# A GNN kernel: the sender rows of the first twelve steps of the joint pass gathered in two earlier sections, into a buffer of their own

## The edit

In the first section DVE copies the sender indices of nine steps out of the loaded pairs, PE transposes them, DVE writes them as integers to `idx_e`, and POOL issues 36 gathers (nine steps of four) into a new buffer `ahead`. The sum over the partitions that POOL has to make for DVE now stands after the fourth of them. In the tables' section POOL issues 12 more (three steps of four) after its seven window gathers. In the joint pass POOL starts at step 12, and does not wait before step 20; DVE and ACT read the sender rows of steps 0 to 11 from `ahead`, and both wait at the head of the pass until all 48 gathers have landed. A loop that gathers again is added for unsorted edges, and is passed over here.

```diff
--- before.py
+++ after.py
@@ -137,6 +137,10 @@
         ztile = sb("ztile", [P, 4 * P])
         picks = ExitStack()
         pick = sb_in(picks)("pick", [NB // 4, 4, NX])
+        FIRST, MORE = 9, 3
+        AHEAD = FIRST + MORE
+        ahead = sb_in(picks)("ahead", [P, 4 * AHEAD, D])
+        ahead_in = outer.enter_context(nc.semaphore("ahead_in"))
         listed = ExitStack()
         sb = sb_in(listed)
         ext = sb("ext", [P, NB + 2, 2], I32)
@@ -157,6 +161,9 @@
             sb = sb_in(ctx)
             ps = ctx.enter_context(nc.psum_tensor("ps_start", [P, NT], F32))
             ps_hist = ctx.enter_context(nc.psum_tensor("ps_hist", [G7 * HI, G7, LO], F32))
+            ps_idx = ctx.enter_context(nc.psum_tensor("ps_idx", [P, 4, FIRST], F32))
+            raw_e = sb("raw_e", [FIRST, 4, P])
+            idx_e = sb("idx_e", [P, FIRST, 4], I32)
             ramp_i = sb("ramp_i", [P, NT], I32)
             ramp = sb("ramp", [P, NT])
             dsts = sb("dsts", [P, NB], I32)
@@ -201,6 +208,9 @@
             ti = sb("ti", [1, 2])
             ti2 = sb("ti2", [1, 2], I32)
 
+            c_raw_e = sem("c_raw_e")
+            c_idx_p = sem("c_idx_p")
+            c_idx_e = sem("c_idx_e")
             c_in = sem("c_in")
             c_const = sem("c_const")
             c_ch = sem("c_ch")
@@ -231,8 +241,14 @@
                     pool.wait_ge(c_const, 4)
                     nc.gpsimd.affine_select(out=ident[:, :], in_=ident[:, :], compare_op=ALU.not_equal, fill=1.0,
                                             base=0, pattern=[[-1, P]], channel_multiplier=1).then_inc(c_const, 1)
-                    pool.wait_ge(c_down, 1)
-                    nc.gpsimd.partition_all_reduce(down[:, 1:2], down[:, 0:1], P, RADD).then_inc(c_down, 1)
+                    pool.wait_ge(c_idx_e, 1)
+                    for n in range(4 * FIRST):
+                        if n == 4:
+                            pool.wait_ge(c_down, 1)
+                            nc.gpsimd.partition_all_reduce(down[:, 1:2], down[:, 0:1], P, RADD).then_inc(c_down, 1)
+                        nc.gpsimd.indirect_dma_start(
+                            out=ahead[:, n, :], out_offset=None, in_=x[:, :],
+                            in_offset=bass.IndirectOffsetOnAxis(ap=idx_e[:, n // 4, n % 4:n % 4 + 1], axis=0)).then_inc(ahead_in, 16)
 
                 @block.sync
                 def _(sp):
@@ -272,6 +288,12 @@
                     hist_out = ps_hist[:, :, :].rearrange("p g l -> p (g l)")
                     nc.tensor.matmul(hist_out, *zeros7, start=True, stop=False)
                     for quarter in range(4):
+                        if quarter == 2:
+                            pe.wait_ge(c_raw_e, 1)
+                            pe.wait_ge(c_const, 8)
+                            for t in range(4):
+                                ins = nc.tensor.transpose(ps_idx[:, t, :], raw_e[:, t, :], ident[0:FIRST, 0:FIRST])
+                            ins.then_inc(c_idx_p, 1)
                         pe.wait_ge(c_hot, quarter + 1)
                         for c in range(NB // 4 * quarter, NB // 4 * (quarter + 1), G7):
                             nc.tensor.matmul(hist_out, is_hi[:, c:c + G7, :].rearrange("p g h -> p (g h)"),
@@ -307,6 +329,12 @@
                     link(nc.vector.scalar_tensor_tensor(lof[:, :], hif[:, :], -float(LO), bidf[:, :], ALU.mult, ALU.add))
 
                     for quarter in range(4):
+                        if quarter == 2:
+                            dve.wait_ge(c_raw, 16)
+                            nc.vector.tensor_copy(raw_e[:, :, :], raw[0:FIRST, :, :, 0]).then_inc(c_raw_e, 1)
+                        if quarter == 3:
+                            dve.wait_ge(c_idx_p, 1)
+                            nc.vector.tensor_copy(idx_e[:, :, :].rearrange("p c t -> p t c"), ps_idx[:, :, :]).then_inc(c_idx_e, 1)
                         n = NB // 4
                         cs = slice(n * quarter, n * quarter + n)
                         for hot, part_of, width in ((is_hi, hif, HI), (is_lo, lof, LO)):
@@ -423,6 +451,10 @@
             pr1 = sb("pr1", [P, 2], I32)
             er1 = sb("er1", [P, DE])
             et1 = sb("et1", [DE, P])
+            again = sb("again", [P, D])
+            g_pl = sem("g_pl")
+            g_again = sem("g_again")
+            g_put = sem("g_put")
             psE = ctx.enter_context(nc.psum_tensor("psEs", [DE, P], F32))
             g_in = sem("g_in")
             g_row = sem("g_row")
@@ -519,6 +551,16 @@
                                 out=edge_s[:, :], out_offset=bass.IndirectOffsetOnAxis(ap=pl1[:, 0:1], axis=0),
                                 in_=er1[:, :], in_offset=None).then_inc(g_sc, 16)
                             held(pool, g_sc, 32 * i + 32)
+                        pool.wait_ge(ahead_in, 64 * FIRST)
+                        with pool.Fori(0, 4 * FIRST) as i:
+                            pool.dma_start(pr1[:, :], srcdst_s[bass.ds(P * i, P), :]).then_inc(g_pl, 16)
+                            held(pool, g_pl, 16 * i + 16)
+                            nc.gpsimd.indirect_dma_start(
+                                out=again[:, :], out_offset=None, in_=x[:, :],
+                                in_offset=bass.IndirectOffsetOnAxis(ap=pr1[:, 0:1], axis=0)).then_inc(g_again, 16)
+                            held(pool, g_again, 16 * i + 16)
+                            nc.gpsimd.tensor_copy(ahead[:, bass.ds(i, 1), :].rearrange("p o d -> p (o d)"), again[:, :]).then_inc(g_put, 1)
+                            held(pool, g_put, i + 1)
                         pool.sem_inc(passed, 1)
 
             with nc.Block() as block:
@@ -612,6 +654,11 @@
                         nc.gpsimd.indirect_dma_start(
                             out=win[:, g, :], out_offset=None, in_=dst_flat.rearrange("e o -> (e o)").rearrange("(o e) -> o e", o=1),
                             in_offset=bass.IndirectOffsetOnAxis(ap=slot7[:, 0, g:g + 1], axis=1)).then_inc(t_win, 16)
+                    pool.wait_ge(t_last, 1)
+                    for n in range(4 * FIRST, 4 * AHEAD):
+                        nc.gpsimd.indirect_dma_start(
+                            out=ahead[:, n, :], out_offset=None, in_=x[:, :],
+                            in_offset=bass.IndirectOffsetOnAxis(ap=idx_t[:, n // 4, n % 4, 0:1], axis=0)).then_inc(ahead_in, 16)
 
                 @block.sync
                 def _(sp):
@@ -788,6 +835,14 @@
                 loc_g = local_rows[0:NB].rearrange("(g k) e -> g (k e)", k=4)
                 ITER, REST = NB // 32, 2
 
+                def is_ahead(g):
+
+                    return isinstance(g, int) and g < AHEAD
+
+                def edge_rows_of(g, r, j):
+
+                    return ahead[:, 4 * g + j, :] if is_ahead(g) else xx[r][:, 4 + j, :]
+
                 with nc.Block() as block:
                     @block.sync
                     def _(sp):
@@ -811,8 +866,9 @@
 
                     @block.gpsimd
                     def _(pool):
-                        for g in range(NQ):
-                            past(pool, normed, g - 7)
+                        for g in range(AHEAD, NQ):
+                            if g >= AHEAD + 8:
+                                pool.wait_ge(normed, g - 7)
                             for j in range(4):
                                 nc.gpsimd.indirect_dma_start(
                                     out=xx[g % 8][:, 4 + j, :], out_offset=None, in_=x[:, :],
@@ -820,6 +876,7 @@
 
                     @block.scalar
                     def _(act):
+                        act.wait_ge(ahead_in, 64 * AHEAD)
                         act.wait_ge(w_ps, 1)
                         nc.scalar.copy(WT[:, :], psB[0][:, :]).then_inc(w_sb, 1)
                         act.wait_ge(w_zero, 5)
@@ -842,7 +899,8 @@
                                 past(act, turned, 2 * (g4 - 7))
                                 past(act, h_st[r4], 16 * (turn4 - 1))
                                 for j in range(8):
-                                    ins = nc.scalar.activation(hh[r4][:, j, :], xx[r4][:, j, :], ACT.Relu, bias=nmr[q][:, j:j + 1],
+                                    row = xx[r4][:, j, :] if j < 4 else edge_rows_of(g4, r4, j - 4)
+                                    ins = nc.scalar.activation(hh[r4][:, j, :], row, ACT.Relu, bias=nmr[q][:, j:j + 1],
                                                                scale=rstd[q][:, j:j + 1])
                                 ins.then_inc(normed, 1)
                             if live(5):
@@ -858,6 +916,8 @@
                         nc.vector.memset(wa1z[:, :], 0.0).then_inc(w_zero, 1)
                         for q in range(4):
                             nc.vector.memset(s2z[q][:, :, :], 0.0).then_inc(w_zero, 1)
+
+                        dve.wait_ge(ahead_in, 64 * AHEAD)
 
                         def emit(i, r, live):
                             g1, r1, turn1 = before(i, r, 1, 8)
@@ -872,10 +932,12 @@
                             if live(1):
```

(6 more changed lines are left out.)

## The computation

```python
def reference(x, src, dst, edge_attr_64, ...):
    # x 50000 x 128, src and dst 50000 (sorted by dst), edge_attr_64 50000 x 64, all f32 / int32
    h = jnp.maximum(_layernorm(x), 0.0)
    x = x + _L0_gnn_ref(h, W, a, (src, dst))      # attention over the edges
    h = jnp.maximum(_layernorm(x), 0.0)
    x = x + _L1_gnn_ref(h, edge_attr_64, ..., src, dst)   # edge MLP, mean by dst, node MLP, LayerNorm
    return x

def _L0_gnn_ref(x, W, a, edge_index):
    h = x @ W
    src, dst = edge_index
    s1, s2 = h @ a[:128, 0], h @ a[128:, 0]
    e = jax.nn.leaky_relu(s1[src] + s2[dst], negative_slope=0.2)
    msgs = jax.nn.softmax(e)[:, None] * h[src]
    return jax.ops.segment_sum(msgs, dst, num_segments=50000)
```

## The kernel as it stood

| | us |
|---|---|
| time, median of 3 runs (lowest to highest) | 2933.44 (2932.5 to 2941.38) |
| the profiled execution, its own time | 2930.81 |
| its span | 2929.3 |
| POOL busy in the span | 1686.0 (58%) |
| ACT busy in the span | 1120.3 (38%) |
| POOL's 392 gathers of the joint pass, first to last start | 110.3 to 605.5 |

### One profiled run, no edit

One profiled execution on the slowest core, in us unless ns is written; L12 is line 12 of the kernel. 1 busy time (PEld: TensorE's weight loads), 2 busy tenths in 40 slices (PEclk: granted clock), 3 DMA queues, 4 the chain that ended last, 5 costly groups with the idle time before them and its releaser, 6 DMA issues. The chain is left out here.

```text
span 2929.3 us, 60409 instructions
## 1 busy us (share of the span) xinstructions
PE 2452.8 (84%) x13912; PEld 1830.2 (62%) x13912; DVE 1625.4 (55%) x6197; ACT 1120.3 (38%) x2563; POOL 1686.0 (58%) x1779
## 2 busy tenths in 40 slices
PE   1288888888658888887999999999765999999996
PEld 1166666678548788874555555555454777777774
DVE  6566666644756666661222222222264688888886
ACT  0277777740004455551222222222100455555554
POOL 0477777730323742227777777777433466666666
PEclk6588988885559999998999999999855999999998
DMA  9377777753559999995555555555355666666664
GB/s 370 110 209 206 207 210 211 205 155 108 171 151 296 339 333 318 316 302 145 150 158 151 157 150 157 152 156 152 108 173 152 188 200 199 202 203 198 200 198 132
DMA packets 675828, 578.29 MB, mean 197 GB/s; under 512 B 69279, under 2 KB 540745, under 8 KB 675716
## 3 DMA queue, kind: packets, MB, share of 16 engines
q1 hardware_dynamic: 530916, 341.46, 40.8%
q0 software_dynamic: 51648, 115.25, 14.0%
q10 hardware_dynamic: 93152, 120.16, 11.5%
HBM read 372.57 MB, written 204.03 MB: 197 GB/s over the span
## 5 line engine op out<-in xcount | busy, mean ns | idle before, releaser
L1572 POOL DMA_INDIRECT got<-part,idx_h x596 | 582.8, 978 | 181.5 <-issue 181.5
L817 POOL DMA_INDIRECT xx<-in_x,idx_t x392 | 377.0, 962 | 139.8 <-issue 118.3
L1651 DVE TENSOR_TENSOR mb<-psM,b2B 128x512 f32<-128x512 f32 x98 | 67.8, 691 | 540.4 <-PE psM L1609 540.4
L1400 POOL DMA_INDIRECT dst<-part,idx_h x188 | 178.2, 948 | 274.9 <-ACT ho L1435 164.2
L845 ACT ACTIVATE hh<-xx,nmr,rstd 128x128 f32<-128x128 f32 x784 | 311.0, 479 | 0.0
L1631 ACT ACTIVATE G<-psH,b1c 128x512 f32<-128x512 f32 x196 | 124.0, 683 | 432.0 <-PE psH L1603 432.0
L1806 ACT ACTIVATE z<-v,nmr,rstd 128x128 f32<-128x128 f32 x392 | 161.5, 482 | 281.8 <-DVE nmr L1833 281.8
L1248 PE MATMUL psAf<-ohf,rowsf 128*128 128x128 f32 x704 | 168.5, 416 | 102.8 <-DMA rowsf<-m_rows 46.3
L878 DVE BATCH_NORM_STATS2 stat<-xx 128x6 f32<-128x128 f32 x784 | 160.5, 277 | 164.0 <-issue 124.6
L1740 POOL TENSOR_TENSOR y<-z,gammaB 128x512 f32<-128x512 f32 x98 | 124.7, 1273 | 213.1 <-DVE o L1844 142.0
L1609 PEld LDWEIGHTS psM<-W2s,G 128*128 128x128 f32 x1568 | 182.3, 192 | 73.5 <-issue 73.5
(11 more groups left out here) (275 smaller groups left out, 5329.1 us busy)
## 6 DMA issues: line engine op xcount, KB each, us to landing
pt<-part SPq DMA_DIRECT2D x196, 256.0 KB
part<-ztile ACTq DMA_DIRECT2D x7, 3584.0 KB, 26.4
xx<-in_x SPq DMA_DIRECT2D x98, 256.0 KB
db<-local_rows SPq DMA_DIRECT2D x98, 256.0 KB
h_rows<-hh SPq DMA_DIRECT2D x98, 256.0 KB, 2.9
rows<-h_rows SPq DMA_DIRECT2D x392, 64.0 KB
x<-in_x SPq DMA_DIRECT2D x98, 256.0 KB
x1b<-xo ACTq DMA_DIRECT2D x98, 256.0 KB
```

The lines of the kernel that those rows point to most:

```text
L817: nc.gpsimd.indirect_dma_start(out=xx[g % 8][:, 4 + j, :], out_offset=None, in_=x[:, :], in_offset=bass.IndirectOffsetOnAxis(ap=idx_t[:, g ...
L1400: nc.gpsimd.indirect_dma_start(out=tile[:, :], out_offset=None, in_=h1[:, :], in_offset=bass.IndirectOffsetOnAxis(ap=idx_h[:, g, j, 1:2], ...
L1572: nc.gpsimd.indirect_dma_start(out=got[g % 3][:, c, j, :], out_offset=None, in_=h1[:, :], in_offset=bass.IndirectOffsetOnAxis(ap=idx_h[:, ...
```

## Timing with the edit

Run time went down by 0.93%.

| | before | changed |
|---|---|---|
| time, median of 4 runs each | 2935.09 us | 2905.3 us |
| lowest to highest | 2932.5 to 2941.38 | 2903.47 to 2913.35 |
| span of the profiled execution | 2929.3 us | 2903.9 us |

The ratio of changed to before is 0.9907, with a 95% interval of 0.9885 to 0.9928: by this ratio the kernel became faster by about 27 us (0.93% of 2935); the medians differ by 29.8 us.

The account below looks back on a forecast made before the run. The prediction took POOL's gather pace to bound the joint pass: 464 us against 497, about 33 us saved, less 8 us charged for a longer first section, giving 2908 us, between 2897 and 2928.

Parts of the forecast that it names:

- The cause: Joint pass: POOL sets the pace at 5.07 us per step of four gathers; 48 gathers taken from it are 61 us.
- The stall at the start: Joint pass: POOL fills the eight-buffer ring in 40 us, then waits until step 12 is normalized at about 69 us.
- the pace of the other engines with rows in store: Joint pass: PE, ACT and DVE need 4.1 us a step at most, estimated 4.5 us with waits on one another.
- The late start: First section: may grow through queue competition, about 6 us, and DVE's two copies, 1 us; charged 8 us.
- the fill leave the queues at 67 us: First section: the zero fill holds the DMA queues until about 67 us, competing with 2.4 MB of gathered rows.
- The sum: Whole kernel: about 33 us saved in the joint pass, against 8 us charged for the first section; forecast 2908 us.
- The feared case: First section: early gathers at half pace under saturated queues end it 40 us later, kernel 2940 us; chance of slower 0.07.

## Afterwards

### Why the prediction was right, and where its terms were off

The forecast was 2908 us (2897 to 2928) and the measurement 2905.3 us. The cause that it named is the one that the runs show. Two of its terms were too small, on opposite sides.

**The cause.** The joint pass ends when POOL has issued its last gather, and the change takes 48 of 392 gathers out of it. The pass, from its first gather to its last, took 495.3 us before and 455.5 us after. With the early gathers kept and 48 gathers put back on POOL late in the pass it took 515.5 us, and the kernel 2959.4 us, by its ratio to the kernel before 57 us more than the changed kernel: each gather on POOL costs its 1.25 us to the last one. With 12 gathers moved instead of 48 the pass took 480.1 us, 15.2 less than before, and the kernel 14 us less. So a gather's 0.94 to 0.96 us and the 0.30 us behind it set the length of the pass, and not the other engines (PE busy 81%, ACT 74%, DVE 70% before).

**The stall at the start, right as a mechanism, too large.** The forecast said that POOL, with a ring of eight steps, fills it in 40 us and must then wait until step 12 is normalized, about 69 us into the pass. That stall is there: 22.0 us of idle time that ACT's normalization ends. But step 12 was done 62.0 us into the pass, though the first normalization began at 12.4 us instead of the 11 forecast. The term that was off is the pace of the other engines with rows in store, forecast as 4.5 us a step: the twelve steps from the first normalization at 135.24 us to that of step 12 at 181.66 took 3.87 us each, which is ACT's own work (it was busy 34.2 of 35 us there). The 4.5 us were an estimate, PE's 4.1 us with waits added, and neither part held while rows were in store: ACT hardly waited, and PE, whose granted clock was 1.00 in this stretch (the 2.4 GHz level) instead of 0.90 in the mean, was busy 34.0 of 35 us, 3.8 us a step. So the pass saved 39.8 us instead of 33.

**The late start, too small.** The forecast charged 8 us for the first section and had POOL end just ahead of DVE, at 68 us. The pass began 12.6 us later. DVE's chain accounts for 3.9 us of it (its last instruction ended at 73.4 instead of 69.5 us). The other 8.7 us, by difference, come from the early gathers, which hold the section open until the last one has landed, at 81.6 us. POOL ended at 80.0 us and not at 68 mainly for two pauses that no row of before shows, since POOL waited for DVE anyway at that point: 5.97 us for the first gather and 5.96 us before the sum over the partitions. The sum ended at 38.2 us instead of 27.4; the 32 gathers behind it took 41.8 us instead of 40. With six steps instead of nine gathered in this section POOL was through at 63.4 us, DVE set the end, and the pass began 2.6 us late. With the two pauses removed the pass began only 1.3 us earlier than in the changed kernel timed beside it, because a gather issued at 73 us, behind a zero fill that keeps the DMA queues full to about 79 us, takes 6.7 us to land instead of 2.6. So the pauses alone are not what the late start costs; the full queues and the count of gathers are a part of it too. The forecast also had the fill leave the queues at 67 us. That is when its last large transfer had been issued; the queues were full until between 73 and 74 us before the change and until about 79 us after it, and a gather issued well before that landed late.

The pause before the sum is not a wait in full DMA queues: with the fill held back, and the queues 7% busy, it was 5.64 us. The Trainium skill, "GPSIMD Engine Reference", section "Instruction dispatch", states that the first call to a freshly loaded kernel pays a load of about 6 us that no instruction of the profile shows. The 5.96 us here agree in size; that they are this load is shown by no run. The first gather's 5.97 us have the same size. But a spare gather at 4.3 us, with no wait ahead of it, took 1.22 us, and a long wait does not explain it either: the first gather of the kernel before, behind 52.9 us of idle time, took 1.46 us. What makes the difference is open.

**The sum.** 39.8 us less 12.6 us are 27, against the forecast 33 less 8, 25. The two errors, 7 us and 5 us, largely cancel: that the forecast came so near is luck.

**The feared case.** That the early gathers run at half their pace under the fill did not come about: behind the sum most of them took 0.94 to 1.1 us, with 0.30 between. They land late there, 6.7 us after their issue in the median, but only the last one's landing counts.

### What to carry to other kernels

Where one engine issues at a fixed pace to the end of a stage, work moved off it is worth its full pace, less the time it then stands at the buffers' depth: work out that stall with the other engines' pace with rows in store, not with their pace while they starve. Work put into an "idle" stretch of another section costs nothing only if its last transfer lands before that section's own last instruction; count landing under the traffic there, not the end of the issue. An engine that waits may be hiding a pause in its wait, here about 6 us ahead of POOL's sum, and this shows as soon as the stretch is filled.

### What the runs showed of the hardware

- The same gather of 128 rows of 512 bytes landed 2.5 us after its issue with the DMA queues nearly free, and mostly 6.3 to 6.9 us after it beside a fill, with the queues at about 400 GB/s; POOL's time for issuing it stayed mostly at 0.94 to 1.1 us. The Trainium skill, "DMA: Bandwidth & Descriptors", section "Anatomy of one DMA — SWDGE (gpsimd) path", gives as a fit for one DMA 2.0 us plus the bytes at 436 GB/s, about 2.2 us by estimate for these 64 KB. That is near the first number; the second shows what other traffic adds.
- By its timing, a section's end waited for the landing of gathers for which no instruction of it waits: the next section's first instruction came 8.3 to 8.4 us behind the last landing in three traces, whether POOL had ended 9.9 or 13.9 us ahead of it. The end of the zero fill, which ACT's queue issues, was no such mark: the next section began about 3 us behind it with six steps gathered, and over 10 us behind it in the changed kernel.
- Changing from gathers to the sum over the partitions cost POOL 5.6 to 6.1 us in each trace in which it stood between them, and nothing visible in the three traces in which it stood behind a wait of 22 to 23 us.
